# The windowed attention sublayer: early half's tiles first, in pairs, with each mask matmul issued twice

## What was changed

The order of the tiles becomes 5, 6, 7, 0, 1, 2, 3, 4 (before: 0 to 7), with the units of tiles 5 and 6, and of 0 and 1, interleaved in pairs of head groups. The operands of half 1 are built first; those of half 0, with the transposes of its input, are built amid the units. Three projections with their rotations and splits move ahead of the GLU sublayer's last down projection, and the transposes of the half that was normalised first go amid its gate and up matmuls. Each finished tile is transposed and projected by itself, instead of four together. VectorE now copies the late half's transposed input and its spread keys, which ScalarE copied before. Each bank's mask matmul is issued twice; both start the accumulation anew, so the second writes the same values again.

```diff
-W_E = ND + 6 + 2 * ND
+W_E = 6 + ND
+X_AT = 4
+MASKED = 2
...
-W_HALVES = [(2, W_SOON), (2, W_LATE)] + [(tile, half) for half in (W_OUT, W_END) for tile in range(2)]
-T_ORDER = [TH * half + k for half in (W_OUT, W_END) for k in range(TH)]
-UNITS = [(t, g) for t in T_ORDER for g in range(NG)]
+W_HALVES = [(tile, half) for half in (W_SOON, W_LATE) for tile in (2, 0, 1)]
+T_ORDER = [TH + 1, TH + 2, TH + 3, 0, 1, 2, 3, TH]
...
+def two_tiles(a, b):
+
+    return [(t, g) for pair in ((0, 1), (2, 3)) for t in (a, b) for g in pair]
...
+UNITS = two_tiles(TH + 1, TH + 2) + one_tile(TH + 3) + two_tiles(0, 1) + one_tile(2) + one_tile(3) + one_tile(TH)
+LAST_UNIT = [max(k for k, u in enumerate(UNITS) if u[0] == t) for t in T_ORDER]
...
-    before = [("R", 0, 1), ("v", W_SOON), ("x1",), ("R", 1, 1)] + rows("k", 0, W_SOON) \
-        + [("R", i, k) for i in (2, 3) for k in range(2)] + rows("k", 0, W_LATE) + rows("q", 0, W_OUT) + q_rows(1, W_OUT)
-    late = {0: q_rows(2, W_OUT), 1: q_rows(3, W_OUT), 2: [("v", W_LATE)],
-            3: [("R", 4, 0)], 4: [("R", 4, 1)], 5: [("R", 5, 0)], 6: [("R", 5, 1)]}
...
+    early = [("R", 0, 1), ("R", 1, 0), ("R", 1, 1)]
+    before = rows("k", 0, W_SOON) + rows("q", 0, W_SOON) + rows("q", 1, W_SOON) + [("R", 2, 0), ("R", 2, 1), ("v", W_SOON)]
+    k_late, q_late = later("k", 0, W_LATE), [later("q", g, W_LATE) for g in range(NG)]
+    late = {0: [("x1",)], 2: later("q", 2, W_SOON), 3: later("q", 3, W_SOON), 4: [("R", 3, 1)], 5: [("v", W_LATE)],
+            6: [("R", 4, 0)], 7: [("R", 4, 1)], 8: k_late[:1], 9: k_late[1:], 10: q_late[0], 11: q_late[1],
+            12: [("R", 5, 0)], 13: [("R", 5, 1)], 14: q_late[2], 15: q_late[3]}
...
+    tail = [("pv", last), ("proj", last - 1), ("acc", last), ("norm", 0, 0), ("norm", 0, 1), ("accT", last), ("outT", last),
+            ("norm", 0, 2), ("proj", last), ("new",), ("norm", 1, 0), ("norm", 1, 1), ("norm", 1, 2)]
...
                     if item[0] == "outT":
-                        for c in range(ND):
-                            r_done(dve.tensor_copy(xT[:, c, W_FIRST * P:W_FIRST * P + HALF], r_slot()[:, :]))
+                        t = T_ORDER[item[1]]
+                        r_done(dve.tensor_copy(xT[:, :, t * P:(t + 1) * P],
+                                               r_slot()[:, 0:ND * P].rearrange("p (c n) -> p c n", c=ND)))
...
                             ps = pair[(n // 2 - 1) % 2][:, z, :]
-                            pe.matmul(ps.rearrange("p (h n) -> p h n", h=HG), idb[:, :],
-                                      wmaskb[:, int(t == 0):int(t == 0) + 1, :].to_broadcast([P, HG, P]), start=True, stop=False)
+                            for again in range(MASKED):
+                                pe.matmul(ps.rearrange("p (h n) -> p h n", h=HG), idb[:, :],
+                                          wmaskb[:, int(t == 0):int(t == 0) + 1, :].to_broadcast([P, HG, P]),
+                                          start=True, stop=(again < MASKED - 1))
...
                     for fc in chunks:
                         if (half, fc) == (0, LEAD):
                             new_x(s - 1, halves_in(s)[1])
+                        if (half, fc) == (1, X_AT) and SUBLAYERS[s] == GLU:
+                            new_x(s, halves_out(s)[0])
...
                 gate_up(1, range(AHEAD, NF))
-                if s < len(SUBLAYERS) - 1:
-                    new_x(s, halves_out(s)[0])
+                if SUBLAYERS[s] == GLU:
+                    pe.wait_ge(ld_watt, 16)
+                    for item in W_EARLY:
+                        tile_rows(*item[1:])
                 down(1)
```

More of the change, by code:

```diff
@@ L144, in e_chunk @@
 def e_chunk(s, i):
-    return e_before(s) + i + 1 + (ND if s and i >= LEAD else 0)
+    return e_before(s) + i + 1 + (ND if s and i >= LEAD else 0) + (ND if SUBLAYERS[s] == GLU and i >= NF + X_AT else 0)
 OUT_FIRST = {ATT: 1, GLU: 1, WATT: 0, MOE: 0, BIN: 1, TERN: 1}
@@ L391, with uT_slot, one_tile @@
 W_OUT, W_END = halves_out(SUBLAYERS.index(WATT))
-W_FIRST = TH * W_OUT
-W_HALVES = [(2, W_SOON), (2, W_LATE)] + [(tile, half) for half in (W_OUT, W_END) for tile in range(2)]
-T_ORDER = [TH * half + k for half in (W_OUT, W_END) for k in range(TH)]
-UNITS = [(t, g) for t in T_ORDER for g in range(NG)]
+assert (W_SOON, W_LATE) == (W_END, W_OUT) == (1, 0)
+W_HALVES = [(tile, half) for half in (W_SOON, W_LATE) for tile in (2, 0, 1)]
+T_ORDER = [TH + 1, TH + 2, TH + 3, 0, 1, 2, 3, TH]
+A_AT = (2, 3, 6, 7)
+def uT_slot(k):
+    t, g = UNITS[k]
+    return (NG * T_ORDER.index(t) + g) % UW
+def two_tiles(a, b):
+    return [(t, g) for pair in ((0, 1), (2, 3)) for t in (a, b) for g in pair]
+def one_tile(t):
+    return [(t, g) for g in range(NG)]
+UNITS = two_tiles(TH + 1, TH + 2) + one_tile(TH + 3) + two_tiles(0, 1) + one_tile(2) + one_tile(3) + one_tile(TH)
+LAST_UNIT = [max(k for k, u in enumerate(UNITS) if u[0] == t) for t in T_ORDER]
 def windowed_plan():
@@ L401, in rows, with later @@
         return [("s", side, g, x, half) for x in range(TWO)]
-    def q_rows(g, half):
-        return [("q", g, x, half) for x in range(TWO)]
-    before = [("R", 0, 1), ("v", W_SOON), ("x1",), ("R", 1, 1)] + rows("k", 0, W_SOON) \
-        + [("R", i, k) for i in (2, 3) for k in range(2)] + rows("k", 0, W_LATE) + rows("q", 0, W_OUT) + q_rows(1, W_OUT)
-    late = {0: q_rows(2, W_OUT), 1: q_rows(3, W_OUT), 2: [("v", W_LATE)],
-            3: [("R", 4, 0)], 4: [("R", 4, 1)], 5: [("R", 5, 0)], 6: [("R", 5, 1)]}
-    for g in range(NG):
-        for x in range(TWO):
-            late[7 + TWO * g + x] = [q_rows(g, W_END)[x]]
+    def later(side, g, half):
+        return [("q", side, g, x, half) for x in range(TWO)]
+    early = [("R", 0, 1), ("R", 1, 0), ("R", 1, 1)]
[4 more added lines that the diff above has]
+            12: [("R", 5, 0)], 13: [("R", 5, 1)], 14: q_late[2], 15: q_late[3]}
     plan = []
@@ L419, in windowed_plan @@
             plan.append(("flush", k))
[L420 to L432, removed]
-    last = NT - 1
-    return before, plan + [("pv", last), ("acc", last), ("accT", last)]
+        step = {k - 3 - last: n for n, last in enumerate(LAST_UNIT)}
+        if 2 in step:
+            plan.append(("acc", step[2]))
+        if 1 in step:
+            plan.append(("pv", step[1]))
+        if 6 in step:
+            plan.append(("proj", step[6]))
+        if k >= 3:
+            plan.append(("uT", k - 3))
+        if 3 in step:
+            plan.append(("accT", step[3]))
+        if 4 in step:
+            plan.append(("outT", step[4]))
+    last = NT - 1
+    tail = [("pv", last), ("proj", last - 1), ("acc", last), ("norm", 0, 0), ("norm", 0, 1), ("accT", last), ("outT", last),
+            ("norm", 0, 2), ("proj", last), ("new",), ("norm", 1, 0), ("norm", 1, 1), ("norm", 1, 2)]
+    assert all(plan.count((kind, n)) == 1 for kind, top in (("pv", 7), ("acc", 7), ("accT", 7), ("outT", 7), ("proj", 6))
+               for n in range(top))
+    return early, before, plan + tail
 PLANS = {s: attention_plan(s) for s, kind in enumerate(SUBLAYERS) if kind == ATT}
-W_BEFORE, W_PLAN = windowed_plan()
+W_EARLY, W_BEFORE, W_PLAN = windowed_plan()
 W_RING = [item for item in W_PLAN if item[0] == "S"]
@@ L474, in uses_of_r @@
     n = R_ATT + R_GLU
-    for item in W_BEFORE + W_PLAN:
-        n += {"R": 1, "v": 1, "q": 2, "uT": 1, "accT": 1, "outT": ND, "proj": 1}.get(item[0], 0)
+    for item in W_EARLY + W_BEFORE + W_PLAN:
+        n += {"R": 1, "v": 1, "x1": ND, "q": 2, "uT": 1, "accT": 1, "outT": 1, "proj": 1}.get(item[0], 0)
         if item == ("uT", gi):
@@ L566, in build @@
         rope = A[:, :, :].rearrange("p t n -> p (t n)").rearrange("p (k n) -> p k n", k=2)
-        w_buf = (rest, y_f)
+        w_buf = (y_f, rest)
         v_own = V[:, 0:NT * KV, :].rearrange("p (t h) c -> p t h c", t=NT)
@@ L792, in lowest @@
                                    ALU.subtract).then_inc(w_lo, 1)
+            for item in W_EARLY:
+                if item[2]:
+                    lowest(item[1])
+            pool.wait_ge(xn_ready, 2 * NT)
+            pool.memset(kw_op[:, :, 0:WIN], 0.0).then_inc(k_ones, 1)
+            pool.wait_ge(k_ones, 1)
+            pool.memset(v_back[0:WIN, 0, :, :], 0.0).then_inc(w_blank, 1)
             for item in W_BEFORE:
@@ L917, in attention, with highest @@
                 copy_transposed(halves_out(s)[1])
+            def highest(i):
+                rows = P if W_HALVES[i][0] < 2 else KV * HD
+                act.wait_ge(w_rows, i + 1)
+                act.activation(piece[0:rows, i % 4, 0, :], w_buf[i % 2][0:rows, 0, :], ACT.Copy).then_inc(w_hi, 1)
             def windowed(s):
                 n_acc = ACC0[s]
[L922 to L926, removed]
                 def spread_to(item):
@@ L962, in windowed @@
                         n_acc += 1
-                for half in reversed(halves_out(s)):
-                    copy_transposed(half)
+                    if item[0] == "new":
+                        copy_transposed(W_OUT)
```

(121 more changed lines are left out.)

11 lines of the change are left out of this document (2 added, 9 removed).

## The program it belongs to

```python
q = q * cos + rotate_half(q) * sin          # 16 heads of 16
k = k * cos + rotate_half(k) * sin          # 4 heads, each repeated 4 times
q1, q2 = (q[..., :SUB], q[..., SUB:])       # SUB = 8
k1, k2 = (k[..., :SUB], k[..., SUB:])
a1 = einsum('bhqd,bhkd->bhqk', q1, k1) * scale
a2 = einsum('bhqd,bhkd->bhqk', q2, k2) * scale
allowed = (col <= row) & (col >= row - WINDOW + 1)     # WINDOW = 64
p1, p2 = softmax(a1 + neg), softmax(a2 + neg)          # neg: -inf where not allowed
diff = relu(p1 - lam[None, :, None, None] * p2)
diff = diff / (diff.sum(axis=-1, keepdims=True) + 1e-06)
out = einsum('bhqk,bhkd->bhqd', diff, v)
return out.transpose(...).reshape(b, s, N_HEADS * HEAD_DIM) @ Wo
```

## Baseline

| | before |
|---|---|
| median of 3 runs | 1154.64 us (1154.28 to 1155.13) |
| the profiled execution | 1155.26 us, span 1153.4 us |
| PE (TensorE matmul) busy in the span | 1001.0 us, 87% |
| DVE (VectorE) busy | 716.9 us, 62% |
| ACT (ScalarE) busy | 527.2 us, 46% |
| POOL (GpSimd) busy | 331.9 us, 29% |
| mean granted TensorE clock, whole span | 0.895 |

### Profiler output for the unedited kernel

The page is one execution under the profiler, slowest core; times in us unless marked ns, Lnnn a source line. Parts: engine busy times, 40 slices in busy tenths (PEclk is TensorE's granted clock), DMA queues, the critical chain, the costliest instruction groups (busy, mean ns, idle before and its releaser), DMA issues. The chain is left out here.

```text
span 1153.4 us, 16469 instructions
## 1 busy us (share of the span) xinstructions
PE 1001.0 (87%) x5914; PEld 569.1 (49%) x5914; DVE 716.9 (62%) x2013; ACT 527.2 (46%) x1131; POOL 331.9 (29%) x464
## 2 busy tenths in 40 slices
PE   6999998888889877899999999997757988888795
PEld 2544554774344445437437544444443544445584
DVE  1667773877597894531432467777291588777585
ACT  3566656431566872210110557664304355565432
POOL 3211112331376871000000221112461054432142
PEclk8989999988586876899999889999877899999897
DMA  6000000103000000200000020000000000000001
GB/s 232 1 1 1 1 1 1 51 1 162 18 1 2 1 1 2 106 0 1 1 0 1 1 109 2 2 1 1 1 0 1 1 1 1 1 2 1 1 1 37
DMA packets 4324, 21.60 MB, mean 19 GB/s; under 512 B 377, under 2 KB 1657, under 8 KB 3220
## 3 DMA queue, kind: packets, MB, share of 16 engines
q1 hardware_dynamic: 4244, 20.55, 4.7%
HBM read 19.01 MB, written 1.05 MB: 17 GB/s over the span
## 5 line engine op out<-in xcount | busy, mean ns | idle before, releaser
L901 ACT ACTIVATE PB<-pair 128x1024 f32<-128x1024 f32 (+3 forms) x288 | 223.2, 811 | 135.3 <-PE pair L1638 133.8
L1139 DVE CUSTOM_DVE_ANT_0 junk<-bank,cst 128x128 bf16<-128x128 f32 (+3 forms) x384 | 171.2, 487 | 114.6 <-PE bank L1622 112.3
L734 POOL TENSOR_SCALAR_AFFINE_SELECT PB<-PB 128x256 f32<-128x256 f32 x192 | 79.0, 414 | 327.4 <-ACT PB L901 325.1
L1142 DVE TENSOR_REDUCE pmx<-bank 128x1 f32<-128x512 f32 x192 | 122.7, 684 | 55.9 <-PE bank L1622 54.8
L1622 PE MATMUL bank<-KO_r,QO_r 64*128 64x512 f32 (+3 forms) x576 | 140.2, 417 | 11.1 <-DVE A L1217 3.9
L1654 PE MATMUL pvb<-PB,V 128*32 128x512 f32 (+3 forms) x1152 | 125.3, 507 | 10.8 <-ACT PB L901 8.0
L1622 PEld LDWEIGHTS bank<-KO_r,QO_r 64*128 64x128 f32 x576 | 71.5, 189 | 113.6 <-DVE pmx L1139 38.9
L1634 PE MATMUL pair<-QO_r,KO_r 64*128 64x512 f32 (+3 forms) x576 | 114.3, 387 | 12.7 <-ACT PB L901 11.5
L740 POOL TENSOR_TENSOR parts_r<-y_f,parts_r 128x512 fp32r<-128x512 f32 x24 | 30.7, 1280 | 314.4 <-ACT parts_r L872 314.4
L955 ACT ACTIVATE KO<-pair,nm 128x128 f32<-128x128 f32 x256 | 90.0, 385 | 42.0 <-DVE nm L1302 41.9
L1638 PE MATMUL pair<-ms,sel_r 64*128 64x512 f32 (+3 forms) x576 | 101.0, 343 | 0.0
(11 more groups left out here) (211 smaller groups left out, 1708.0 us busy)
## 6 DMA issues: line engine op xcount, KB each, us to landing
WF<-in_moe_gu SPq DMA_DIRECT2D x1, 3520.0 KB, 11.2
WA<-in_w_att SPq DMA_DIRECT2D x3, 1024.0 KB, 9.4
WF<-in_tern_w SPq DMA_DIRECT2D x1, 3072.0 KB, 10.1
V<-in_moe_d SPq DMA_DIRECT2D x1, 1792.0 KB, 7.3
xT<-in_xT SPq DMA_DIRECT2D x2, 512.0 KB, 5.8
X<-in_x SPq DMA_DIRECT2D x1, 1024.0 KB, 10.5
A<-in_rope SPq DMA_DIRECT2D x1, 1024.0 KB, 4.7
out<-X SPq DMA_DIRECT2D x2, 512.0 KB, 2.9
```

Source lines behind the costliest of these rows:

```text
L734: pool.affine_select(p2, p2, pattern=[[0, 2], [1, P]], compare_op=ALU.is_ge, fill=0.0, base=0, channel_multiplier=-1).then_inc(causal, 1)
L901: act.activation(pb[:, st % 2, 2 * i:2 * i + 2, 0:n], ps[:, :, 0:n], ACT.Exp, scale=scale)\
L1139: r_done(dve.tensor_tensor_reduce(junk[:, (r_used - 1) % 3, 0:n], ps[:, 0:n], tri[:, HALF - n:HALF], 1.0, LOWEST, ALU.add, ALU.max, accum_ ...
L1142: r_done(dve.tensor_reduce(to, ps[:, 0:n], AX.X, ALU.max))
```

## A guess before measuring

VectorE and TensorE were taken to share the limit from the second sublayer's end to the first expert matmul. 1154.6 - 16 - 5 + 8 + 3 = 1144.6, with 3 us returned by pairs 1142 us; range 1129 to 1152, 8 times in 10.

## Measured

About level: a run takes 0.42% less time than it did.

The changed kernel takes 1149.16 us, the median of 20 runs (1146.15 to 1153.93); the kernel before takes 1154.36 us on the same chips, the median of 20 (1150.44 to 1156.45). The ratio is 0.9958, with a 95% interval of 0.9949 to 0.9967: faster by 0.42%, about 5 us, where 12.6 us were forecast.

What follows compares the result with a forecast made beforehand.

Steps and rivals of the forecast that it cites:

- The start: From the GLU down projections to the first windowed scores: first scores near 278 us instead of 293.86, 16 us less.
- What goes back into the units: In the run of 32 units: VectorE takes over a rotation, copies and residuals, about 8 us more.
- the pairing: In the units: pairs of tiles, with fewer stalls, may return 3 us.
- The second mask matmul: In the units: more TensorE work makes the clock rise sooner and fits between VectorE's items; 3 us of loss.
- The feared 31 us: In the units: clock stays low, TensorE bounds, the second mask's 31 us all come on the path; 1173 us, 0.11 slower.
- The end: Before the first expert matmul: one tile left to project, one transpose block and its copy; about 5 us less.

## Afterwards

### Why the prediction was wrong

The direction was right and the size was not: 1142 us were forecast, a gain of 12.6 us, with 1152 as the upper bound; the kernel took 1149.16 us against 1154.36, a gain of 5.2 us. The time lay in the range, but the gain was less than half of the one forecast. The main cause: a rotation and four spreads that the change moved into the pipelined run of units stood too close to each other there and held up the units; with these items placed otherwise, and nothing removed, the kernel took 1139.50 us.

The windowed sublayer handles 32 units, one for each tile and group of four heads. "The stretch of the units" is the time from the first to the last unit's first score maximum.

- **The start.** Forecast 16 us less, since the first scores need only one half's operands and three rotations run ahead of the previous sublayer's last projections. The first mask matmul moved from 293.86 to 279.63 us and the first maximum by 14.5 us. The mechanism was right, the size off by 1.5 us, which is within what executions differ by: in six other kernels with the same code up to there the first mask matmul came at 276.4 to 278.2 us, 15.7 to 17.5 us earlier than before.
- **What goes back into the units. This step failed.** The forecast put 8 us for the operand building moved among the 32 units, by VectorE's durations, plus 3 for the second mask, less 3 for the pairing: 8 net. The stretch of the units grew from 133.1 to 147.3 us, by 14.2; about 4 us of that lie within what executions differ by, as another trace of the same code was 4.0 us shorter up to unit 16. As a sum of VectorE's work the 8 us were near: its busy time in the stretch grew from 107.8 to 113.7 us, by 5.9. Taking that sum for the price on the path was the error, as if VectorE were the limit throughout. It was not: even in the kernel before it was busy 107.8 of 133.1 us, less than in the two windows that the forecast read (8.73 and 9.45 of 10 us), and from 360 to 380 us after the change 11.72 of 20 us. What counted was where the moved items stand in an in-order list. The late half's last rotation and its three-way split stood right ahead of the spreads that read it (selector matmuls that bring the queries into the layout of the scores), so TensorE waited 4.56 us, and its clock was at 0.50 for the 6.8 us behind that; and four spreads stood two to a unit, alternating with VectorE's copies, so ScalarE and GpSimd ran dry. Two neighbouring unit steps took 12.5 and 7.5 us where later ones take about 3.2.
- **The main cause of the small gain, by experiment.** With that rotation moved four units up and nothing else changed the kernel took 1143.02 us (ratio to the kernel before 0.9905, against 0.9958 for the change as made). With the four spreads also given out one to a unit it took 1139.50 us (ratio 0.9875, interval 0.9860 to 0.9891), the two steps 4.5 and 3.6 us and the stretch of the units 135.9 us, with VectorE as busy as in the change as made (113.3 us). So the placing of two rotation items and four spreads is what holds back 0.8% of the time, 9 to 10 us, with the same work and both masks. The gain with them placed so, 1.25% or 14.4 us, is a little above the 12.6 us that were forecast.
- **What stays open.** Up to unit 16 the kernel so repaired took 87.5 us, the kernel before 77.3; from there on 48.4 against 55.8. How much of either belongs to the moved work, to the pairing of tiles or to the clock was not taken apart, and the 3 us put down for the pairing were not tested.
- **The second mask matmul.** The forecast was 3 us of loss, on the argument that more work makes the clock rise sooner. The clock does rise: 1.00 with the mask twice, 0.89 with it once, in 380 to 425 us. The price is somewhat larger. With the mask issued once and all else as changed the ratio was 0.9894 (0.9867 to 0.9921) in one set of runs and 0.9928 (0.9903 to 0.9952) in another, against 0.9958 (0.9949 to 0.9967): 3.5 to 7.4 us of loss, the smaller with intervals that just touch. In the traces 3.6 us show in the stretch of the units. In the kernel before, the second mask alone cost nothing: 1152.69 against 1154.00 us, ratio 0.9985 (0.9969 to 1.0000), the clock from 280 to 380 us rising from 0.72 to 0.81. Which units of the new order pay was not settled: with the mask twice in the first 17 or in the last 15 units the ratios were 0.9955 and 0.9916, and their intervals overlap. The feared 31 us appeared nowhere, and were too many as work: they are 64 times a listed duration, and these durations overlap. With the second issue TensorE's busy time in the stretch of the units was 127.0 us, without it 117.6, so it added 9.5 us.
- **The end.** From the last unit's first maximum to the first expert matmul: forecast 5 us less, measured 2.7, and only 1.3 in the two kernels with the rotation moved (25.3 us against 26.6), whose code there is the same. One tile instead of four is left to be projected, as foreseen. But the first half's normalisation, which used to run amid the units, now stands on VectorE ahead of the last tile's division, and TensorE waits for that. The timeline of after shows it:

```profile
441.74 0.60 PE L1855 MATMUL bank<-cst,acc 128*128 128x128 f32 x4
...
442.86 0.38 DVE L1111 BATCH_NORM_AGGREGATE mv<-stats 128x2 f32<-128x6 f32 x4
...
445.45 0.16 DVE L1107 SCALAR_TENSOR_TENSOR lnv<-lnv 128x4 f32<-128x4 f32 x1
445.65 0.18 DVE L1359 SCALAR_TENSOR_TENSOR rc<-r,bank 128x16 f32<-128x16 f32 x1
...
446.63 0.44 PE L1864 MATMUL bank<-cst,A 128*128 128x128 f32 x2 [4.29 <-DVE A L1361]
```

The transposed sums are there at about 442.3 us, VectorE takes them up at 445.65, after the normalisation's twelve small steps, and TensorE stands 4.29 us. That this explains what is missing from the 5 us is read from the trace and not shown; no kernel with another order was run.

Had the forecast asked, for each moved item, how far ahead of its reader it stands, the place of the 12.5 us step could have been seen before the run: the rotation at units 12 and 13 and its first reader at unit 14, with three engines between, in the list of the diff itself.

### What to carry to other kernels

When work is moved from a serial prologue into a pipelined loop, its price isn't the sum of its durations on the busiest engine: here that sum grew by 5.9 us and the loop by 14.2. Look up for each moved item how many steps lie between the item and its first reader, and how many engines the result passes on the way; with in-order engines a reader placed one step behind can hold up all of them, and here one wait of 4.56 us and four items given out in pairs took back 9 to 10 us of a gain of 14.5. Matmuls added to hold the clock up are to be measured in each order of the work: here 64 of them cost nothing in the old order and some us in the new one.

### What was not expected of the hardware

The same code ran at different granted clocks from one execution to the next, and the time went with the clock, by several us. Among six executions of the kernel with the mask once, the two with a mean clock of 0.908 took 1147.4 and 1147.5 us, the four with 0.915 or 0.916 took 1138.5 to 1139.7. This kernel was profiled twice. From the first expert matmul to the end it took 699.1 us in one execution (1145.7 less 446.62) and 693.5 us in the other (1139.6 less 446.15), behind the sublayer that the change acts on. The windows from 760 us, the slower one first:

```profile
760.00:820.00 60.00, 46.96 (x365) 25.14 (x364) 34.39 (x109) 28.38 (x44) 14.07 (x33) 0.86 0.00 1
820.00:860.00 40.00, 26.57 (x90) 18.82 (x84) 29.95 (x96) 5.27 (x9) 26.64 (x16) 0.70 0.00 1
860.00:900.00 40.00, 33.43 (x129) 20.43 (x128) 11.28 (x39) 14.60 (x20) 4.71 (x4) 0.83 0.00 1
```

```profile
760.00:820.00 60.00, 45.31 (x367) 23.92 (x365) 34.46 (x109) 28.40 (x45) 16.18 (x34) 0.91 0.00 1
820.00:860.00 40.00, 24.70 (x92) 17.08 (x92) 30.80 (x95) 6.67 (x11) 26.52 (x16) 0.79 0.00 0
860.00:900.00 40.00, 34.16 (x138) 20.43 (x133) 15.36 (x52) 15.91 (x23) 5.11 (x4) 0.91 0.00 1
```

The clock is 0.86, 0.70 and 0.83 in the first, 0.91, 0.79 and 0.91 in the second. In the same way the first maximum of the scores came between 277.2 and 280.7 us in the changed kernel and its six variants, whose code up to the first mask is the same, with a clock of 1.00, 0.89 or 0.79 from 264 to 280 us. So a single trace resolves differences of 3 us in such stretches poorly, and the 3.6 us that the traces show for the second mask matmul are of that size. Why the clock differs between executions of the same code, no run here shows.
